# Cross-attention and feed-forward: row maxima from 32-row matmuls on the keys themselves, in two rounds

## The chip, the cores and the metric

The kernel runs on one core of one Trainium2 chip. The metric is the device time of one execution in microseconds (us). Three runs of the kernel before took 1159.07, 1160.04 and 1160.74 us, the median is 1160.04.

## The reference, cut to what matters

```python
# x (4, 2048, 512), context (4, 128, 384), 16 heads of 32
q = layernorm(x) @ w_q + b_q
k = context @ w_k + b_k
v = context @ w_v + b_v
scores = einsum('bqhd,bkhd->bhqk', q, k) / sqrt(32)
x = x + (softmax(scores) @ v) @ w_o + b_o
n = layernorm(x)
real = n @ cos(theta + theta_noise)
imag = n @ sin(phi + phi_noise)
x = x + sqrt(real * real + imag * imag)
```

## The kernel before, in words

The 8192 rows of `x` are cut into 32 tiles of `T = 256` rows (two sub-tiles `w` of 128 rows). A tile belongs to one of four batches and meets 128 keys in 16 heads. The heads are numbered by `g` (four groups, the column blocks of 128 of the projections) and `j` (the head inside the group, 32 rows of the array each).

The loop runs over steps `s`. In step `s` four tiles are at work at once: tile `s` is in attention and output projection, tile `s + 1` (`q_tile`) in its query projection and the search of its row maxima, tile `s + 2` (`t1`) in its first layer norm and transposes, tile `s - 1` (`ffn`) in its feed-forward. Each of the five engines has a program of its own, written out by hand, and takes its instructions in that order; semaphores join them. Nothing reorders the work.

Matrices that must be accurate are held as a high and a low part in the `F32R` type, and `product3` (L846) makes each product out of three matmuls. `feed_forward(0)` to `feed_forward(3)` are such products, 12 matmuls of 512 columns each: cosine and sine for `w = 0`, then for `w = 1`.

The softmax needs a row maximum before the exponential. It comes from a rough score (high parts only) and reaches the true scores as one more row of the stack `qstack` (row 96, `MAXROW`). The path of the maximum is this. TensorE multiplies 128 queries by `kmask`, a matrix of 128 rows and 512 columns which holds the keys of four heads on its block diagonal and zero elsewhere, so that one matmul gives the scores of four heads (`scores_for_max`, L947). There are 8 such matmuls in a step, numbered `i = 4 w + g`. They go round the four PSUM banks of `scores` and `values_sums`. VectorE reduces each bank to four maxima (`maxima`, L702). Two transposes bring the 16 maxima of each query into a row (L1014), ScalarE negates them into `negmax` (L591), and a DMA of SyncE's queue puts them into row 96 of `qstack` (L356). `pair_scores` (L886) of the next step waits for that.

ScalarE fills `kmask` anew for each tile with four copies of 32 rows out of `kstack` (L602), since the batch changes from tile to tile. `kstack` is filled once at the start by 12 DMAs, eight of them out of `kt_hi`, which then lies in the buffer of `att_t` (L320).

`row_stats` (L678), `x_stats` (L689 and L683) and `normalise` (L672) are the layer norms on VectorE; between the last two stand two small operations of GpSimd (L412, L414). `residual` (L695) adds the output projection to `xres`. `transposes` (L964) is TensorE's transpose of `xn`. The values' products (L896) are matmuls of 32 columns of weights, four side by side in the array (`tile_position=(0, HD * j)`).

Of the kernel before, what the change touches and what calls it, by code (L numbers as in the profile page):

```python
# [20 lines left out]
F32 = mybir.dt.float32  # L21
F32R = mybir.dt.float32r

P = 128
# [29 lines left out]
STACK_CONSTS = 2  # L54
# [64 lines left out]
def xattn_ffn(nc, x, ctx_768, w_q, b_q, w_k, b_k, w_v, b_v, w_o, b_o, theta, phi, theta_noise, phi_noise, out):  # L119
    with ExitStack() as stack:  # L120
# [27 lines left out]
        kmask = sb("kmask", [P, NG, HG, LK], F32R)  # L148
# [29 lines left out]
        kt_hi = att_t[:].rearrange("p a f t -> p (a f t)").rearrange("p (g b k) -> p g b k", g=NG, b=NB)  # L178
# [4 lines left out]
        scores = ps("scores", [P, 2, 2, T])  # L183


        values_sums = ps("values_sums", [P, 2, 2, T])
# [18 lines left out]
        khi_stacked = sem("khi_stacked")  # L205
# [31 lines left out]
        kmask_ready = sem("kmask_ready")  # L237
# [31 lines left out]

        def smax_bank(i):  # L270

            bank = (scores, values_sums)[i % 4 // 2][:, i % 2]
            return bank.rearrange("p a t -> p (a t)")
# [22 lines left out]
        def _(sp):  # L296
# [21 lines left out]
            for i, (part, loaded) in enumerate(((kt_hi, khi_stacked), (kt_hi, kstack_loaded), (kt_lo, kstack_loaded))):  # L318
                for j in range(HG):
                    sp.dma_start(kstack[HD * i:HD * (i + 1), j].bitcast(F32),  # L320
                                 part[HD * j:HD * (j + 1)].bitcast(F32)).then_inc(loaded, 16)
# [43 lines left out]
        def _(pool):  # L365
# [11 lines left out]
            pool.memset(kmask[:].bitcast(F32), 0.0).then_inc(stack_filled, 1)  # L377
# [23 lines left out]

            pool.wait_ge(stack_filled, STACK_CONSTS)
# [49 lines left out]
        def _(act):  # L452
# [34 lines left out]
            def step(s):  # L487
# [75 lines left out]
                if q_tile.exists:  # L563
                    wait(act, qstack_loaded, s, 16 * 3 * HG, 16 * 3 * HG)
                    wait(act, smax_mm, s, SUB * NG, SUB * NG)
# [28 lines left out]
                if is_step(s, FIRST):  # L594
                    transposed_hi(t1, xt1, TR1_BANK, tr1_mm, xt1_hi)
                    trig(2)
                    act.wait_ge(stack_filled, STACK_CONSTS)
                    act.wait_ge(khi_stacked, 16 * HG)
                if t1.exists:
                    wait(act, smax_mm, q_tile, SUB * NG, SUB * NG)  # L600
                    for j in range(HG):
                        last = act.activation(kmask[HD * j:HD * (j + 1), :, j, :],  # L602
                                              kstack[0:HD, j, :, t1.batch, :].bitcast(F32), ACT.Copy)
                    last.then_inc(kmask_ready, 1)
# [24 lines left out]
        def _(dve):  # L629
# [34 lines left out]
            def step(s):  # L664
# [33 lines left out]
                def maxima(some):  # L698
                    for i in some:
                        w, g = i // NG, i % NG  # L700
                        wait(dve, smax_mm, q_tile, SUB * NG, i + 1)
                        dve.tensor_reduce(rowmax[:, w].rearrange("p (j g) -> p g j", g=NG)[:, g],  # L702
                                          smax_bank(i).rearrange("p (j k) -> p j k", j=HG),
# [69 lines left out]
                if q_tile.exists:  # L773
# [3 lines left out]
                    maxima(range(2))  # L777
                if s.exists:
                    residual(1)
                if q_tile.exists:  # L780
                    maxima(range(2, 4))
# [6 lines left out]
                if q_tile.exists:  # L788
                    maxima(range(4, SUB * NG))
# [51 lines left out]
        def _(pe):  # L841
# [34 lines left out]
            def step(s):  # L876
# [42 lines left out]
                if is_step(s, 0):  # L919
                    pe.wait_ge(kstack_loaded, 16 * 2 * HG)  # L920
# [20 lines left out]
                def scores_for_max(some):  # L941

                    for i in some:
                        w, g = i // NG, i % NG
                        if i >= 4:
                            wait(pe, max_ready, q_tile, SUB * NG, i - 3)
                        pe.matmul(smax_bank(i), qt[:, 0, g, P * w:P * (w + 1)],  # L947
                                  kmask[:, g].rearrange("p j k -> p (j k)"), start=True, stop=True).then_inc(smax_mm, 1)
# [37 lines left out]
                if q_tile.exists:  # L986
                    wait(pe, kmask_ready, q_tile, 1, 1)
# [3 lines left out]
                    scores_for_max(range(4))  # L991
# [4 lines left out]
                if q_tile.exists:  # L996
# [70 lines left out]
```

## Time and profile before

| | |
|---|---|
| median of three runs | 1160.04 us |
| the profiled execution, its own time | 1162.34 us |
| its span, first to last instruction | 1160.5 us |
| TensorE matmuls busy | 1096.6 us (94%) |
| VectorE busy | 825.9 us (71%) |
| ScalarE busy | 644.8 us (56%) |
| GpSimd busy | 284.1 us (24%) |
| TensorE's mean granted clock | 0.98 |

The span runs from the first to the last instruction on the core; the execution's own time holds also what lies around it, 1.8 us here. Busy shares are means over the whole execution, with its start and its end. Matmul rows give a start and a duration with the filling and draining of the array, so that neighbours overlap: the pitch, from one start to the next, tells what a matmul costs.

### The profile page before, as it was taken

The numbers are of one execution on the slowest core, as the hardware profiler recorded it, in microseconds if no ns is written. First come the engines' busy times: TensorE is split into PE (matmuls) and PEld (weight loads), VectorE is DVE, ScalarE is ACT, GpSimd is POOL, SyncE is SP. The second block draws the span as 40 slices with busy tenths as digits, with TensorE's granted clock in tenths as the row PEclk, the third lists the DMA queues.
The fourth block names the chain that finished last, engine by engine and source line by source line (L and its number), as shares of the span: only waits on it lengthen the run. The fifth ranks groups of instructions, "written<-read, shape, count | busy, mean of one in ns | idle before, by whom it ended". The sixth has DMA issues, their size and how long they took to land.

```text
span 1160.5 us, 19757 instructions
## 1 busy us (share of the span) xinstructions
PE 1096.6 (94%) x7292; PEld 859.3 (74%) x7292; DVE 825.9 (71%) x1714; ACT 644.8 (56%) x1178; POOL 284.1 (24%) x304
## 2 busy tenths in 40 slices
PE   4767999999999999999999999999999999999997
PEld 2445877777777777777777777787777777777775
DVE  5796677777777776777777677677777777777653
ACT  3355455666555556655555666555566655555642
POOL 6483121222122112212211221222122212212211
PEclk8877999999999999999999999999999999999999
DMA  6932333222333331233333223333322233333210
GB/s 226 219 99 47 74 92 92 75 56 54 92 92 92 92 89 55 51 82 92 92 92 92 66 53 68 92 92 92 92 76 53 56 92 92 92 92 84 56 45 36
DMA packets 35550, 98.01 MB, mean 84 GB/s; under 512 B 9344, under 2 KB 10368, under 8 KB 35072
## 3 DMA queue, kind: packets, MB, share of 16 engines
q1 hardware_dynamic: 30992, 80.51, 26.5%
q10 hardware_dynamic: 4464, 16.25, 5.5%
q8 instruction: 58, 0.95, 0.4%
q14 instruction: 36, 0.29, 0.1%
HBM read 25.96 MB, written 16.78 MB: 37 GB/s over the span
## 4 chain that ended last, share of the span: by engine, by line
PE 76%; DVE 15%; ACT 3%; DMA 2%; issue 2%; POOL 1%; SPq 0%; POOLq 0%; ACTq 0%
PE gen L846 51%; PE values_sums L896 9%; PE scores L886 6%; DVE att_t L731 6%; PE gen L964 5%; PE scores L947 2%; PE values_sums L947 2%; DVE att L740 2%; DVE att_t L727 2%; DVE rden L744 2%; ACT rden L503 1%; DMA xres<-in_x_dram 1%; DVE att L748 1%; ACT rden L498 1%; DMA kstack<-att_t 1%
## 5 line engine op out<-in xcount | busy, mean ns | idle before, releaser
L511 ACT ACTIVATE squares<-gen 128x512 f32<-128x512 f32 x128 | 76.5, 598 | 343.1 <-PE gen L846 339.7
L846 PE MATMUL gen<-wo,att_t 128*128 128x512 f32 x768 | 193.9, 401 | 16.8 <-DVE att_t L731 16.8
L846 PEld LDWEIGHTS gen<-xt,wq 128*128 128x128 f32 x1536 | 186.0, 188 | 26.3 <-issue 26.3
L846 PE MATMUL gen<-xt,wq 128*128 128x256 f32 x1536 | 199.1, 285 | 0.0
L846 PE MATMUL gen<-wsin,xt 128*128 128x512 f32 x768 | 196.4, 399 | 0.0
L846 PE MATMUL gen<-wcos,xt 128*128 128x512 f32 x768 | 189.9, 396 | 2.5 <-DVE xt L718 1.7
L846 PEld LDWEIGHTS gen<-wo,att_t 128*128 128x128 f32 x768 | 142.6, 189 | 55.0 <-DVE att_t L731 20.7
L419 POOL TENSOR_TENSOR xres<-xres,squares 128x512 f32<-128x512 f32 x62 | 83.8, 1373 | 388.5 <-ACT squares L559 388.5
L846 PEld LDWEIGHTS gen<-wcos,xt 128*128 128x128 f32 x768 | 144.0, 188 | 38.2 <-DVE xt L718 2.0
L846 PEld LDWEIGHTS gen<-wsin,xt 128*128 128x128 f32 x768 | 140.0, 188 | 30.1
L493 ACT ACTIVATE probs<-scores 128x512 f32<-128x512 f32 x256 | 139.0, 599 | 18.4 <-PE scores L886 17.9
L412 POOL TENSOR_TENSOR vareps<-meanvar,eps 128x2 f32<-128x2 f32 x64 | 21.2, 331 | 443.2 <-DVE meanvar L683 443.2
L718 DVE TENSOR_TENSOR xt<-gen,xt 128x512 fp32r<-128x512 f32 x128 | 85.0, 685 | 52.3 <-ACT xt L522 52.0
L740 DVE TENSOR_TENSOR att<-values_sums,rden 128x256 f32<-128x256 f32 x128 | 54.1, 422 | 79.8 <-ACT rden L503 42.5
L886 PE MATMUL scores<-qstack,kstack 97*128 97x256 f32 x512 | 92.7, 304 | 2.9 <-DMA qstack<-negmax 2.6
L695 DVE TENSOR_TENSOR xres<-gen,xres 128x512 f32<-128x512 f32 x64 | 44.2, 691 | 71.9 <-PE gen L846 71.9
L672 DVE TENSOR_SCALAR xn<-xres,meanvar,rstd 128x512 f32<-128x512 f32 x128 | 69.8, 586 | 34.3 <-POOL rstd L414 34.3
L731 DVE TENSOR_TENSOR att_t<-att,att_t 128x256 fp32r<-128x256 f32 x128 | 86.5, 676 | 1.1
L886 PEld LDWEIGHTS scores<-qstack,kstack 97*128 97x128 f32 x512 | 71.3, 195 | 18.1 <-ACT probs L493 13.4
L896 PE MATMUL values_sums<-probs,v_sb 128*32 128x256 f32 x1024 | 83.0, 396 | 1.8 <-DVE att L748 1.8
L602 ACT ACTIVATE kmask<-kstack 32x512 fp32r<-32x512 f32 x128 | 80.2, 627 | 6.6 <-DMA kstack<-att_t 5.5
L702 DVE TENSOR_REDUCE rowmax<-values_sums 128x4 f32<-128x512 f32 x128 | 82.0, 683 | 0.0
(107 smaller groups left out, 1476.8 us busy)
## 6 DMA issues: line engine op xcount, KB each, us to landing
qstack<-qt SPq DMA_DIRECT2D x384, 128.0 KB, 5.0
xres<-in_x_dram ACTq DMA_DIRECT2D x31, 512.0 KB, 6.2
out_dram<-xres SPq DMA_DIRECT2D x31, 512.0 KB, 2.9
kstack<-att_t SPq DMA_DIRECT2D x8, 256.0 KB, 9.0
probs<-in_L_xattn_w_q_dram SPq DMA_DIRECT2D x1, 1024.0 KB, 7.2
probs<-in_L_xattn_w_o_dram SPq DMA_DIRECT2D x1, 1024.0 KB, 5.5
kstack<-xt SPq DMA_DIRECT2D x4, 256.0 KB, 10.1
probs<-in_ctx_dram SPq DMA_DIRECT2D x1, 768.0 KB, 4.6
```

The source lines that it names most:

```text
L419: pool.tensor_tensor(xres[:, done.batch, w], xres[:, done.batch, w], sq_real[:, w], ALU.add).then_inc(result_ready, 1)
L493: act.activation(probs[:, k % 4], scores[:, k % 2], ACT.Exp, scale=SCALE).then_inc(exp_done, 1)
L511: act.activation(sq_imag if u % 2 else sq_real[:, u // 2], gen[:, FFN_BANK[u], :], ACT.Square).then_inc(sq_done, 1)
L602: last = act.activation(kmask[HD * j:HD * (j + 1), :, j, :], kstack[0:HD, j, :, t1.batch, :].bitcast(F32), ACT.Copy)
L672: last = dve.tensor_scalar(xn[:, part, w], xres[:, tile.batch, w], meanvar[:, r, 0:1], rstd[:, r:r + 1], ALU.subtract, ALU.mult)
L702: dve.tensor_reduce(rowmax[:, w].rearrange("p (j g) -> p g j", g=NG)[:, g], smax_bank(i).rearrange("p (j k) -> p j k", j=HG), AX.X, ALU.ma ...
L718: dve.tensor_tensor(xt[:, 1, 2 * k:2 * k + 2].rearrange("p f t -> p (f t)"), gen[:, banks[k], :], xt[:, 0, 2 * k:2 * k + 2].rearrange("p f ...
L731: dve.tensor_tensor(att_t[:, 1, g], att[:, g % 2], att_t[:, 0, g].bitcast(F32), ALU.subtract).then_inc(att_ready, 1)
L740: dve.tensor_tensor(a, values_sums[:, g % 2, 1], r, ALU.mult).then_inc(newton_a, 1)
L846: last = pe.matmul(out_, left(a, f), right(b, f), start=(f == 0 and n == 0), stop=(f == FT - 1 and n == 2))
L886: last = pe.matmul(scores[:, k % 2, i], kstack[0:KROWS, j0 + i, g, tile.batch], qstack[0:KROWS, j0 + i, g], start=True, stop=True)
L896: last = pe.matmul(values_sums[HD * j:HD * (j + 1), g % 2, part], ones[:] if part else v_sb[:, s.batch, HD * h:HD * (h + 1)], probs[:, (2 ...
```

## The change

`kmask`, its memset, ScalarE's copies and their semaphores go. `kt_hi` gets a buffer of its own, of the size that `kmask` had, and stays alive. A score for the maxima is now the product of 32 rows of `qt` (one head) with 32 rows of `kt_hi`, 128 columns, at `tile_position=(HD * j, 0)`: head `j` of each group lies in its own 32 rows of the array and writes its own PSUM bank. A round for one sub-tile is 16 such matmuls, and there are two rounds in place of eight wide matmuls. `scores` and `values_sums` become views of one PSUM tensor `attention` with four banks. The first round stands between the two output projections as before. The second stands behind `feed_forward(0)` and waits for the four reductions of the first. `feed_forward(1)` is no longer cut in two around the transposes of the maxima. VectorE reduces all four banks of a round behind each other.

```diff
--- before.py
+++ after.py
@@ -145,7 +144,7 @@
         eps = sb("eps", [P, 2 * SUB])
-        kmask = sb("kmask", [P, NG, HG, LK], F32R)
+        kt_hi = sb("kt_hi", [P, NG, NB, LK], F32R)
         xres = sb("xres", [P, NB, SUB, D])
         xn = sb("xn", [P, 2, SUB, D])
         xt1 = sb("xt1", [P, 2, FT, T], F32R)
...
@@ -175,15 +174,13 @@
         angle_in = [(squares[:, 0:2], xres[:, 3], xres[:, 1], xn[:, 1])[i] for i in ANGLE_BUFFER]
-        kt_hi = att_t[:].rearrange("p a f t -> p (a f t)").rearrange("p (g b k) -> p g b k", g=NG, b=NB)
         kt_lo = xt2[:].rearrange("p a f t -> p (a f t)").rearrange("p (g b k) -> p g b k", g=NG, b=NB)
         gen = ps("gen", [P, 4, 512])
-        scores = ps("scores", [P, 2, 2, T])
-
-
-        values_sums = ps("values_sums", [P, 2, 2, T])
+        attention = ps("attention", [P, HG, 512])
+        scores = attention[:, 0:2].rearrange("p k (i t) -> p k i t", i=2)
+        values_sums = attention[:, 2:4].rearrange("p k (i t) -> p k i t", i=2)
         consts_made = sem("consts_made")
...
@@ -267,11 +262,6 @@
         def rows(w):
             return w.rearrange("(f p) n -> p f n", p=P)
-        def smax_bank(i):
-
-            bank = (scores, values_sums)[i % 4 // 2][:, i % 2]
-            return bank.rearrange("p a t -> p (a t)")
-
         block = stack.enter_context(nc.Block())
         def angle_source(c):
...
@@ -315,10 +305,10 @@
             sp.wait_ge(kthi_ready, NG)
             sp.wait_ge(ktlo_ready, NG)
-            for i, (part, loaded) in enumerate(((kt_hi, khi_stacked), (kt_hi, kstack_loaded), (kt_lo, kstack_loaded))):
+            for i, part in enumerate((kt_hi, kt_hi, kt_lo)):
                 for j in range(HG):
                     sp.dma_start(kstack[HD * i:HD * (i + 1), j].bitcast(F32),
-                                 part[HD * j:HD * (j + 1)].bitcast(F32)).then_inc(loaded, 16)
+                                 part[HD * j:HD * (j + 1)].bitcast(F32)).then_inc(kstack_loaded, 16)
             def step(s):
                 new, done, load = s + 1, s + -2, s + 2
...
@@ -374,7 +364,6 @@
             pool.wait_ge(consts_made, CONSTS)
             pool.memset(kstack[MAXROW:MAXROW + 1].bitcast(F32), 1.0).then_inc(stack_filled, 1)
             pool.wait_ge(stack_filled, 1)
-            pool.memset(kmask[:].bitcast(F32), 0.0).then_inc(stack_filled, 1)
             def add_noise(c):
                 pool.wait_ge(angle_loaded[c], 32)
...
@@ -398,8 +387,6 @@
                     pool.tensor_tensor(y, y, z, ALU.add).then_inc(pool_angle_step, 1)
                 pool.wait_ge(pool_angle_step, n + 9)
                 pool.tensor_scalar(y, y, -SIN_MAX - offset, SIN_MAX - offset, ALU.max, ALU.min).then_inc(pool_angle_step, 1)
-
-            pool.wait_ge(stack_filled, STACK_CONSTS)
             def step(s):
                 new, done = s + 2, s + -2
...
@@ -562,7 +549,7 @@
                         act.preload_act_table_set(EXP_LN_SET)
                 if q_tile.exists:
                     wait(act, qstack_loaded, s, 16 * 3 * HG, 16 * 3 * HG)
-                    wait(act, smax_mm, s, SUB * NG, SUB * NG)
+                    wait(act, smax_mm, s, SUB, SUB)
                     for k in range(2):
                         wait(act, q_mm, q_tile, 2, k + 1)
                         for i in range(2):
...
@@ -594,14 +581,6 @@
                 if is_step(s, FIRST):
                     transposed_hi(t1, xt1, TR1_BANK, tr1_mm, xt1_hi)
                     trig(2)
-                    act.wait_ge(stack_filled, STACK_CONSTS)
-                    act.wait_ge(khi_stacked, 16 * HG)
-                if t1.exists:
-                    wait(act, smax_mm, q_tile, SUB * NG, SUB * NG)
-                    for j in range(HG):
-                        last = act.activation(kmask[HD * j:HD * (j + 1), :, j, :],
-                                              kstack[0:HD, j, :, t1.batch, :].bitcast(F32), ACT.Copy)
-                    last.then_inc(kmask_ready, 1)
                 if ffn.exists:
                     square(2)
...
@@ -695,12 +674,11 @@
                     dve.tensor_tensor(xres[:, s.batch, w], gen[:, WO_BANK[w], :], xres[:, s.batch, w],
                                       ALU.add).then_inc(x2_ready, 1)
-                def maxima(some):
-                    for i in some:
-                        w, g = i // NG, i % NG
-                        wait(dve, smax_mm, q_tile, SUB * NG, i + 1)
-                        dve.tensor_reduce(rowmax[:, w].rearrange("p (j g) -> p g j", g=NG)[:, g],
-                                          smax_bank(i).rearrange("p (j k) -> p j k", j=HG),
+                def maxima(w):
+                    wait(dve, smax_mm, q_tile, SUB, w + 1)
+                    for j in range(HG):
+                        dve.tensor_reduce(rowmax[:, w, NG * j:NG * (j + 1)],
+                                          attention[:, j].rearrange("p (g k) -> p g k", g=NG),
                                           AX.X, ALU.max).then_inc(max_ready, 1)
                 def add_squares(w):
...
@@ -774,11 +752,10 @@
                     wait(dve, maxt_mm, s, 1, 1)
                     if is_step(s, FIRST + 1):
                         values_in(1)
-                    maxima(range(2))
+                    maxima(0)
                 if s.exists:
                     residual(1)
                 if q_tile.exists:
-                    maxima(range(2, 4))
                     if is_step(s, FIRST + 1):
                         trig_rest(3)
                         x_stats()
...
@@ -786,7 +763,7 @@
                 if s.exists:
                     row_stats(s, 1, 1, x2_ready, bn2_done)
                 if q_tile.exists:
-                    maxima(range(4, SUB * NG))
+                    maxima(1)
                     if is_step(s, FIRST + 1):
                         trig_rest(4)
                         values_in(3)
...
@@ -917,7 +894,8 @@
                 if is_step(s, 0):
-                    pe.wait_ge(kstack_loaded, 16 * 2 * HG)
+                    pe.wait_ge(stack_filled, 1)
+                    pe.wait_ge(kstack_loaded, 16 * 3 * HG)
                     pe.wait_ge(v_ready, NB)
                 if s.exists:
                     if not starts_early(s):
...
@@ -938,14 +916,16 @@
                     q_group(g)
                 if is_step(s, FIRST + 1):
                     v_product(1)
-                def scores_for_max(some):
-
-                    for i in some:
-                        w, g = i // NG, i % NG
-                        if i >= 4:
-                            wait(pe, max_ready, q_tile, SUB * NG, i - 3)
-                        pe.matmul(smax_bank(i), qt[:, 0, g, P * w:P * (w + 1)],
-                                  kmask[:, g].rearrange("p j k -> p (j k)"), start=True, stop=True).then_inc(smax_mm, 1)
+                def scores_for_max(w):
+
+                    wait(pe, max_ready, q_tile, SUB * HG, HG * w)
+                    for g in range(NG):
+                        for j in range(HG):
+                            rows_j = slice(HD * j, HD * (j + 1))
+                            last = pe.matmul(attention[:, j, LK * g:LK * (g + 1)], qt[rows_j, 0, g, P * w:P * (w + 1)],
+                                             kt_hi[rows_j, g, q_tile.batch], start=True, stop=True,
+                                             tile_position=(HD * j, 0))
+                    last.then_inc(smax_mm, 1)
                 def feed_forward(u, k_tiles=range(FT)):
                     w, weights = u // 2, wsin if u % 2 else wcos
...
@@ -984,37 +964,35 @@
                     wait(pe, xt2_ready, ffn, 2, 2)
                     output_projection(0)
                 if q_tile.exists:
-                    wait(pe, kmask_ready, q_tile, 1, 1)
+                    if is_step(q_tile, 0):
+                        pe.wait_ge(kthi_ready, NG)
                     wait(pe, q_hi, q_tile, 2, 2)
                     wait(pe, att_done, s, NG, NG)
                     wait(pe, exp_done, s, PAIRS, PAIRS)
-                    scores_for_max(range(4))
+                    scores_for_max(0)
                 if s.exists:
                     output_projection(1)
                 if is_step(s, FIRST + 1):
                     v_product(2)
-                if q_tile.exists:
-                    scores_for_max(range(4, 6))
-                    wait(pe, q_ready, q_tile, 2, 2)
                 if ffn.exists and q_tile.exists:
                     wait(pe, xt2_ready, ffn, 2, 2)
+                    wait(pe, q_ready, q_tile, 2, 1)
                     feed_forward(0)
                 if q_tile.exists:
-                    scores_for_max(range(6, SUB * NG))
+                    scores_for_max(1)
+                    wait(pe, q_ready, q_tile, 2, 2)
                 if is_step(s, FIRST + 1):
                     v_product(3)
                     pe.wait_ge(v_ready, 3)
                 if ffn.exists and q_tile.exists:
-                    feed_forward(1, range(FT - 1))
+                    feed_forward(1)
                 if q_tile.exists:
-                    wait(pe, max_ready, q_tile, SUB * NG, SUB * NG)
+                    wait(pe, max_ready, q_tile, SUB * HG, SUB * HG)
                     wait(pe, x2_ready, s, SUB, 1)
                     for w in range(SUB):
                         last = pe.transpose(gen[0:NH, MAXT_BANK, P * w:P * (w + 1)], rowmax[:, w], ident[:])
                     last.then_inc(maxt_mm, 1)
-                if ffn.exists and q_tile.exists:
-                    feed_forward(1, range(FT - 1, FT))
                 if ffn.exists:
                     wait(pe, x2_ready, s, SUB, SUB)
                     feed_forward(2)
```

On TensorE, in the middle of the program, these rows hold one step from the first output projection on (`L846` is `product3`, `L947` the scores for the maxima, `L1014` the transposes of the maxima, `L964` those of `xn`, `L886` the first scores of the next tile). Before:

```order
L846 MATMUL gen<-wo,att_t 128x512 x12
L947 MATMUL scores<-kmask,qt 128x512 x2
L947 MATMUL values_sums<-kmask,qt 128x512 x2
L846 MATMUL gen<-wo,att_t 128x512 x12
L947 MATMUL scores<-kmask,qt 128x512 x2
L846 MATMUL gen<-wcos,xt2 128x512 x12
L947 MATMUL values_sums<-kmask,qt 128x512 x2
L846 MATMUL gen<-wsin,xt2 128x512 x9
L1014 MATMUL gen<-ident,rowmax 16x128 x2
L846 MATMUL gen<-wsin,xt2 128x512 x3
L846 MATMUL gen<-wcos,xt2 128x512 x12
L964 MATMUL gen<-ident,xn 128x128 x8
```

The same place now (`L823` is `product3`, `L925` the scores for the maxima, `L994` and `L944` the two kinds of transposes):

```order
L823 MATMUL gen<-wo,att_t 128x512 x12
L925 MATMUL attention<-kt_hi,qt 128x128 x16
L823 MATMUL gen<-wo,att_t 128x512 x12
L823 MATMUL gen<-wcos,xt2 128x512 x12
L925 MATMUL attention<-kt_hi,qt 128x128 x16
L823 MATMUL gen<-wsin,xt2 128x512 x12
L994 MATMUL gen<-ident,rowmax 16x128 x2
L823 MATMUL gen<-wcos,xt2 128x512 x12
L944 MATMUL gen<-ident,xn 128x128 x8
```

Eight wide matmuls in three places became two blocks of 16 narrow ones. The last three matmuls of the sine product now stand ahead of the transposes of the maxima.

On VectorE, between the low part of the queries and the transposed `xt`, before (`L695` residual, `L678` row statistics, `L702` maxima, `L689` and `L683` statistics of the tile after next, `L672` its normalisation):

```order
L695 TENSOR_TENSOR xres<-gen,xres 128x512
L678 BN_STATS stats<-xres 128x6
L702 TENSOR_REDUCE rowmax<-scores 128x4 x2
L695 TENSOR_TENSOR xres<-gen,xres 128x512
L702 TENSOR_REDUCE rowmax<-values_sums 128x4 x2
L678 BN_STATS stats<-xres 128x6
L702 TENSOR_REDUCE rowmax<-scores 128x4 x2
L702 TENSOR_REDUCE rowmax<-values_sums 128x4 x2
L689 BN_STATS stats<-xres 128x6 x2
L683 BN_AGGR meanvar<-stats 128x2 x2
L672 TENSOR_SCALAR xn<-xres,meanvar,rstd 128x512 x2
```

The same place now:

```order
L674 TENSOR_TENSOR xres<-gen,xres 128x512
L657 BN_STATS stats<-xres 128x6
L680 TENSOR_REDUCE rowmax<-attention 128x4 x4
L674 TENSOR_TENSOR xres<-gen,xres 128x512
L657 BN_STATS stats<-xres 128x6
L680 TENSOR_REDUCE rowmax<-attention 128x4 x4
L668 BN_STATS stats<-xres 128x6 x2
L662 BN_AGGR meanvar<-stats 128x2 x2
L651 TENSOR_SCALAR xn<-xres,meanvar,rstd 128x512 x2
```

The eight reductions are the same in number and size. All four of the first round stand ahead of the second residual, and all four of the second stand behind one signal of TensorE and ahead of the statistics of the tile after next.

## Rows read from the trace of the kernel before

**Rows 1.** One step: us, busy of PE, PEld, DVE, ACT, POOL; clock, DMA share, GB/s.
```profile
625.17:658.78 33.61, 33.10 (x226) 26.29 (x227) 24.38 (x52) 19.55 (x38) 7.29 (x9) 1.00 0.31 79
```

**Rows 2.** TensorE in order of time, one step: start, length, operation, idle before.
```profile
617.54 0.64 PE L886 MATMUL scores<-qstack,kstack 97*128 97x256 f32 x4
618.11 0.64 PE L896 MATMUL values_sums<-probs,v_sb 128*32 128x256 f32 x8
618.57 0.61 PE L896 MATMUL values_sums<-probs,ones 128*32 128x256 f32 x8
...
619.58 0.61 PE L896 MATMUL values_sums<-probs,ones 128*32 128x256 f32 x8
620.12 4.54 PE L846 MATMUL gen<-xt,wq 128*128 128x256 f32 x36
625.17 3.06 PE L846 MATMUL gen<-wo,att_t 128*128 128x512 f32 x12 [0.51 <-DVE att_t L731]
628.07 0.63 PE L947 MATMUL scores<-kmask,qt 128*128 128x512 f32 x2
...
628.99 2.97 PE L846 MATMUL gen<-wo,att_t 128*128 128x512 f32 x12
631.80 0.63 PE L947 MATMUL scores<-kmask,qt 128*128 128x512 f32 x2
632.27 2.96 PE L846 MATMUL gen<-wcos,xt 128*128 128x512 f32 x12
635.07 0.63 PE L947 MATMUL values_sums<-kmask,qt 128*128 128x512 f32 x2
635.53 2.26 PE L846 MATMUL gen<-wsin,xt 128*128 128x512 f32 x9
637.63 0.38 PE L1014 MATMUL gen<-ident,rowmax 128*16 128x128 f32 x2
...
638.56 2.97 PE L846 MATMUL gen<-wcos,xt 128*128 128x512 f32 x12
641.36 1.04 PE L964 MATMUL gen<-ident,xn 128*128 128x128 f32 x8
```

**Rows 3.** The chain that ended last, a piece of it: start, length, work.
```profile
617.71 0.47 PE scores L886 x4
```

**Rows 4.** VectorE in order of time, same step.
```profile
628.34 0.69 DVE L695 TENSOR_TENSOR xres<-gen,xres 128x512 f32<-128x512 f32 x1 [1.03 <-PE gen L846]
...
634.40 1.27 DVE L702 TENSOR_REDUCE rowmax<-scores 128x4 f32<-128x512 f32 x2
...
639.50 1.00 DVE L672 TENSOR_SCALAR xn<-xres,meanvar,rstd 128x512 f32<-128x512 f32 x2 [1.16 <-POOL rstd L414]
...
644.14 1.16 DVE L672 TENSOR_SCALAR xn<-xres,meanvar,rstd 128x512 f32<-128x512 f32 x2
```

**Rows 5.** ScalarE and SyncE's queue in order of time, same step.
```profile
639.25 2.54 ACT L602 ACTIVATE kmask<-kstack 32x512 fp32r<-32x512 f32 x4
...
638.45 0.52 SPq L356 DMA_DIRECT2D qstack<-negmax  x1
```

**Rows 6.** DMA issues by line: count, KB each, us from issue to landing.
```profile
qstack<-negmax SPq DMA_DIRECT2D x32, 16.0 KB, 2.1
```

**Rows 7.** The chain that ended last, at the program's start.
```profile
33.75 9.26 DMA kstack<-att_t
...
43.20 12.78 DMA xres<-in_x_dram
...
56.00 1.30 DVE stats L689 x2
```

**Rows 8.** ScalarE and VectorE in order of time, at the start.
```profile
43.09 0.63 ACT L602 ACTIVATE kmask<-kstack 32x512 fp32r<-32x512 f32 x1 [5.48 <-DMA kstack<-att_t]
...
37.64 0.69 DVE L651 TENSOR_TENSOR wcos<-xres,wcos 128x512 fp32r<-128x512 f32 x1 [1.46 <-ACT wcos L466]
49.90 1.28 DVE L702 TENSOR_REDUCE rowmax<-values_sums 128x4 f32<-128x512 f32 x2
```

More of the change, by code:

```diff
@@ L53 @@
 CONSTS = 5
-STACK_CONSTS = 2
 Q_BANK, WO_BANK, FFN_BANK, MAXT_BANK, TR1_BANK, TR2_BANK = (0, 1), (2, 3), (0, 1, 3, 2), 2, (0, 1), (0, 3)
@@ L204, in xattn_ffn @@
         v_ready = sem("v_ready")
-        khi_stacked = sem("khi_stacked")
         kstack_loaded = sem("kstack_loaded")
@@ L236, in xattn_ffn @@
         qstack_loaded = sem("qstack_loaded")
-        kmask_ready = sem("kmask_ready")
         smax_mm = sem("smax_mm")
```

## The prediction

> **What bounds the kernel now.** I read the busy time by stretch first. A step in the middle lasts 33.61 us, TensorE's matmuls are busy in 33.10 of them, VectorE in 24.38, ScalarE in 19.55 [rows 1]. So TensorE sets the pace, and a microsecond on another engine is worth nothing unless TensorE comes to wait for it. TensorE in order of time shows its one real stop: 0.51 us ahead of the first output projection, for the low part of `att_t` [rows 2]. Behind it stands the part that the change rewrites, 625.17 to 641.36, without a stop. VectorE's rows of the same stretch say how near it is to being waited for: it ends the normalised `xn` of the tile after next at 639.50 + 1.00 = 640.50, and TensorE's transposes of it start at 641.36, a slack of 0.86 us [rows 2, 4]. That slack is what I follow below. The rows of the start show another regime: chains over DMAs, with TensorE waiting [rows 7, 8].
>
> **The price of the eight wide matmuls, removed.** Their blocks take 628.07 to 628.99, 631.80 to 632.27 and 635.07 to 635.53: 0.92 + 0.47 + 0.46 = 1.85 us a step [rows 2].
>
> **The price of a round, added.** No row shows a 32-row matmul, so I build one from the nearest. The values' matmuls use the array in four tiles side by side, eight records in 0.46 us, that is four tiles in 0.23 us [rows 2]: tiles do run together. Going in and out costs time. The four scores ahead take 0.47 us in the chain, but the values start 0.57 us behind them: 0.10 to go in [rows 2, 3]. The last eight records take 0.54 us to the next product instead of 0.46: 0.08 to go out. The first product after a stop takes 2.90 us (625.17 to 628.07), the one at 628.99 takes 2.81: about 0.10 for a first load of weights that nothing hides. A round pays that twice, for its own first weights (here the queries, 128 columns) and for the product behind it.
>
> Within the round each row tile needs new weights for every `g`. A transpose with 128 columns of weights and 128 columns of data has a pitch of (1.04 - 0.27) / 7 = 0.11 us, where 0.27 is the length of one such matmul (0.38 us for two at 637.63, less the pitch) [rows 2]. If four row tiles load and run together, a round has four such pitches, 0.44 us. Round: 0.10 + 0.10 + 0.44 + 0.08 + 0.10 = 0.82, say 0.83. That is 1.66 for two against 1.85: TensorE itself would gain 0.19 us a step. The upper bound of the pitch for working tiles is that of the values, 0.23 for four [rows 2]: if a 128-column matmul of this type is no faster than those of full precision, the round is 0.38 + 0.92 = 1.30, and the two cost 0.75 us more than the eight. Beyond that lies the case that the loads of the four row tiles go one behind the other, 16 x 0.11 = 1.76: a round of 2.14. The lower bound has no cost of going in and out: 0.44. I take 0.83, since both that load and that overlap are seen, each in its own row.
>
> The switching cost is weighed against the Trainium skill in sentences apart. It says (TensorEngine Tiling (Array Packing), Key Properties) that changing the tiling mode drains the engine, which the 0.10 and 0.08 us around the values agree with. TensorE: Matmul & The Clock Gate, section LDWEIGHTS, says that a load is priced by its columns, so that 32 rows of 128 columns cost what 128 rows do; by its 128 / 1.2 = 107 ns, the round would be as by my 0.11 us.
>
> **The wait that the new order makes.** I lay the step out from 628.07, where the rows of before still hold. Round one ends at 628.07 + 0.83 = 628.90, the second output projection (2.81) at 631.71, `feed_forward(0)` at 634.52, round two at 635.35. Its last four matmuls start at 634.52 + 0.20 + 3 x 0.11 = 635.05 and last up to 0.27. VectorE starts 0.11 us behind the end of a matmul (the first output projection ends at 625.17 + 3.06 = 628.23, `residual` starts at 628.34) [rows 2, 4], so at 635.43. Its first four reductions and the second residual and statistics are over by then (`residual` 0.69 and statistics of the same size to 629.7, two pairs of reductions at 1.27 to 632.2, then 1.4 us more) [rows 4].
>
> From there VectorE's order is fixed: four reductions, `x_stats`, GpSimd's two operations, `normalise`. The same instructions in the same order took 634.40 to 640.50 before, 6.10 us [rows 4]. They end at 641.53, and with 0.05 us for the signal TensorE starts its loads at 641.58; without their cover that counts as 641.68. TensorE on its own would be there much earlier: 635.35 + 2.81 (`feed_forward(1)`) + 0.23 (the maxima's transposes: 637.63 to 638.56 is 0.93, of which three matmuls of 0.234 are 0.70) + 2.81 = 641.20 [rows 2]. So the slack of 0.86 us becomes **a stop of 0.48 us**, and the step is 641.68 - 641.36 = +0.32 us. The reason: before, reductions five and six ran during `feed_forward(0)`, only seven and eight came late. Now four stand behind the late signal, a pair (1.27 us) more, and the three sine matmuls that gave them time (0.70 us) stand ahead of the maxima's transposes.
>
> Other waits in that stretch. The maxima's own transposes wait for the fourth reduction, at most 635.43 + 2 x 1.27 = 637.97 [rows 4], and TensorE is there at 635.35 + 2.81 = 638.16; weights are asked for 0.23 earlier: no stop, or up to 0.1, which the later stop takes in. From them to the first `pair_scores`, behind eight transposes, is 637.63 to 641.36 + 8 x 0.11 = 642.24 before and 0.70 less now, 3.9 us [rows 2]; the way of the maxima (0.38 to the end of the matmuls, 0.44 for ScalarE's copy up to the DMA's issue at 638.45, 2.1 to its landing) is 2.9 us [rows 2, 5, 6]: covered. ScalarE loses `kmask`'s 2.54 us [rows 5], which is off the path and gives VectorE's next inputs a little time at most. Against it, VectorE now trails TensorE by nearly 0.9 us more than before, so that its second `normalise`, which already runs slower than the first (1.16 us against 1.00) beside GpSimd's additions [rows 4], lies under them for longer, ahead of transposes that need it. I allow +0.05 us for that, from 0 to 0.15. The stop of 0.51 us for `att_t` stays.
>
> Steps with all of it (a tile in each of the three stages) are `s = 1` to 29. Sum: 29 x (0.32 + 0.05) = **+10.7 us**.
>
> **The start gains.** The 12 DMAs into `kstack` are issued from 31.8 us on. ScalarE waited 5.48 us for one of them before it could copy `kmask` at 43.09, and the load of the second `x` tile stands behind that wait in its queue: issued at 43.20, landed 12.78 us later, and VectorE's statistics start at 56.00, with four reductions stuck behind them [rows 7, 8]. Now that load only waits for the third cosine part, done at 37.64 + 0.69 = 38.33 [rows 8]. It is issued 4.8 us earlier; VectorE is free for it at about 51.8 (two reductions to 51.18, one more small operation) [rows 8], which is 4.2 us earlier. The queue of DMAs is full at that time, so the landing may not move by all of it: 0 to 4.2, I take **-4 us**. `kmask`'s memset (once) is hidden in GpSimd's start.
>
> **Sum.** Span 1160.5 + 10.7 - 4 = 1167.2 us; the profiled execution's own time is 1162.3, which is 2.3 over the median, so I add the 6.7 to the median 1160.04: **1167 us**.
>
> **Rivals.**
> - *A narrow matmul of this type runs at the values' pace* (four tiles in 0.23 us). For it: no row has this type under 256 columns, and packed tiles are only seen at that pace. Against it: with 256 and 512 columns the type is twice to four times as fast. The first round costs 0.47 more, the last four of the second start 0.36 later (three pitches of 0.23 for 0.11), and VectorE's late signal moves by both: 29 x (0.32 + 0.83 + 0.05) - 4 = +31, so 1191 us; half way to that pace gives 1179.
> - *The row tiles' loads do not overlap.* For it: 128 columns of weights per tile, where the values have 32. The first round costs 1.31 more and the last matmuls of the second start 1.32 later: 29 x (0.37 + 2.63) - 4 = +83, so 1243 us.
> - *Faster.* The round has no switching cost and takes 0.44 us: Then `feed_forward(0)` ends at 634.13, the last four start at 634.46, VectorE at 634.84, and its 6.10 us with signal and loads (0.15) give 641.09 for the transposes, 0.27 before those of now: 29 x (-0.27 + 0.05) - 4 = -10, so 1150 us. It is one mechanism at one place, how long TensorE takes to go in and out of row tiles. It decides below about 0.68 us a round: there the step is +0.14 us, and 29 of them are the start's 4 us. Against it stand the 0.10 and 0.08 us around the values.
> - *No change.* The second round is so cheap, or the start gains so much, that the two cancel: 1158 to 1162 us.
>
> **How the numbers follow.** The forecast (1163 to 1175 us) has 0.45, the values' pace or a part of it 0.22, loads in a row 0.06, faster 0.20, no change 0.07. The range reaches 3 us beyond the faster case and beyond the values' pace, 1147 to 1194, and leaves out the loads in a row and the tails. A difference of 0.2%, 2.3 us, is about what a measurement of this kernel can tell. Faster 0.20, same 0.07, slower 0.73.
>
> **What would show it.** In the profile after: 32 records of the 128-column scores a step, four starts within some 20 ns and 0.11 us from one four to the next; a round of 0.83 us from product to product; an idle time of TensorE of about 0.4 to 0.5 us ahead of the transposes of `xn`, put down to VectorE's `normalise`, in each step, where none was; a step of 33.9 to 34.0 us; the statistics of the second `x` tile at about 52 us instead of 56.00. I am wrong if the step is not longer, if the idle time stands elsewhere, or if the fours are 0.2 us or more apart.

## The result, and the profile after

Before 1159.55 us, after 1177.01 us (medians of four runs each), ratio 1.0156 with a 95% interval of 1.0129 to 1.0183. The forecast was 1167: slower was right, its size was not, +17.5 us instead of +7. The profiled execution took 1175.61 us, its span is 1173.8. The kernel before ran again beside every experiment, and the ratios below are to those runs; their medians lie between 1159.96 and 1160.68 us.

One step after, columns as in [rows 1]:

```profile
630.18:664.39 34.21, 33.21 (x250) 25.47 (x250) 25.38 (x52) 17.22 (x34) 7.56 (x9) 1.00 0.30 79
```

The step is 34.21 us against 33.61, +0.60, and 29 x 0.60 = 17.4 us is the whole difference of the medians. TensorE in order of time, as [rows 2]:

```profile
630.18 3.07 PE L823 MATMUL gen<-wo,att_t 128*128 128x512 f32 x12 [0.55 <-DVE att_t L709]
633.18 0.67 PE L925 MATMUL attention<-kt_hi,qt 32*128 32x128 f32 x16
633.78 3.07 PE L823 MATMUL gen<-wo,att_t 128*128 128x512 f32 x12
636.68 2.96 PE L823 MATMUL gen<-wcos,xt 128*128 128x512 f32 x12
639.57 0.67 PE L925 MATMUL attention<-kt_hi,qt 32*128 32x128 f32 x16
640.17 3.07 PE L823 MATMUL gen<-wsin,xt 128*128 128x512 f32 x12
643.08 0.38 PE L994 MATMUL gen<-ident,rowmax 128*16 128x128 f32 x2
643.21 3.05 PE L823 MATMUL gen<-wcos,xt 128*128 128x512 f32 x12
646.47 1.09 PE L944 MATMUL gen<-ident,xn 128*128 128x128 f32 x8 [0.21 <-DVE xn L651]
647.31 0.72 PE L863 MATMUL attention<-qstack,kstack 97*128 97x256 f32 x4
647.87 2.96 PE L823 MATMUL gen<-wsin,xt 128*128 128x512 f32 x12
651.08 1.09 PE L944 MATMUL gen<-ident,xn 128*128 128x128 f32 x8 [0.25 <-DVE xn L651]
```

Reckon each place from the start of the step's first output projection. The first transposes of `xn` start at 16.29 (before 641.36 - 625.17 = 16.19); their first weights are not covered, so that they take 0.05 us longer (0.84 us to the next scores, 0.79 before): +0.15. The second transposes start at 651.08 - 630.18 = 20.90, where the profile before has

```profile
645.52 1.04 PE L964 MATMUL gen<-ident,xn 128*128 128x128 f32 x8
```

at 645.52 - 625.17 = 20.35. They too take 0.05 us longer, 0.60 in all. So the first stop cost a quarter of the loss, 0.15 us, and the rest, 0.45 us, arose behind it. VectorE in order of time, as [rows 4]:

```profile
640.29 2.48 DVE L680 TENSOR_REDUCE rowmax<-attention 128x4 f32<-128x512 f32 x4 [1.80 <-PE attention L925]
645.41 1.00 DVE L651 TENSOR_SCALAR xn<-xres,meanvar,rstd 128x512 f32<-128x512 f32 x2 [1.16 <-POOL rstd L401]
647.85 1.29 DVE L696 TENSOR_TENSOR xt<-gen,xt 128x512 fp32r<-128x512 f32 x2 [0.71 <-ACT xt L509]
649.06 1.97 DVE L651 TENSOR_SCALAR xn<-xres,meanvar,rstd 128x512 f32<-128x512 f32 x2
```

The second `normalise` took 1.97 us where [rows 4] had 1.16. GpSimd in the same stretch:

```profile
647.92 2.82 POOL L423 TENSOR_TENSOR xres<-xres,bo_row 128x512 f32<-128x512 f32 x2
```

These are its additions of the output bias, up to 650.74; VectorE's pair ends at 651.03, behind them. Over 21 steps the durations of the normalisation's line, in ns as least, median and most, are:

```profile
L651 DVE TENSOR_SCALAR xn<-xres,meanvar,rstd x84: 536/544/1522, 303.0 to 991.7; 128x512 f32<-128x512 f32 x84
```

In the profile before, the most was 1001. There the additions of the same step were nearly over when the second `normalise` started at 644.14 [rows 4]:

```profile
642.02 2.54 POOL L436 TENSOR_TENSOR xres<-xres,bo_row 128x512 f32<-128x512 f32 x2
```

### The profile page after: what moved, and what is told of

Same layout as the page of the kernel before. It is cut to its first block, busy times and chain, and to the rows that moved or that the text cites. A ratio compares the mean times of both kernels' runs of the same rounds, so it can differ in the third digit from the quotient of the medians.

```text
span 1173.8 us, 21163 instructions
## 1 busy us (share of the span) xinstructions
PE 1099.4 (94%) x8060; PEld 834.1 (71%) x8060; DVE 853.2 (73%) x1714; ACT 569.8 (49%) x1050; POOL 288.8 (25%) x303
## 3 DMA queue, kind: packets, MB, share of 16 engines
q8 instruction: 64, 1.05, 0.4%
## 4 chain that ended last, share of the span: by engine, by line
PE 52%; DVE 35%; ACT 4%; issue 3%; DMA 3%; POOL 3%; SPq 0%; ACTq 0%; POOLq 0%; DVEq 0%
PE gen L823 31%; PE attention L873 8%; DVE xn L651 7%; DVE rowmax L680 7%; DVE att_t L709 6%; PE gen L944 5%; PE attention L863 5%; DVE xt L696 3%; PE attention L925 3%; DVE stats L668 3%; DVE att L718 2%; DVE att_t L705 2%; DVE rden L722 2%; POOL rstd L401 2%; ACT xt L509 2%
## 5 line engine op out<-in xcount | busy, mean ns | idle before, releaser
L823 PE MATMUL gen<-wo,att_t 128*128 128x512 f32 x768 | 195.9, 404 | 17.0 <-DVE att_t L709 17.0
L823 PEld LDWEIGHTS gen<-xt,wq 128*128 128x128 f32 x1536 | 185.0, 188 | 26.0 <-issue 26.0
L823 PE MATMUL gen<-xt,wq 128*128 128x256 f32 x1536 | 198.2, 285 | 0.0
L680 DVE TENSOR_REDUCE rowmax<-attention 128x4 f32<-128x512 f32 x256 | 158.4, 681 | 54.1 <-PE attention L925 54.1
L823 PE MATMUL gen<-wcos,xt 128*128 128x512 f32 x768 | 192.4, 399 | 2.5 <-DVE xt L696 1.7
L823 PE MATMUL gen<-wsin,xt 128*128 128x512 f32 x768 | 192.8, 399 | 0.0
L823 PEld LDWEIGHTS gen<-wo,att_t 128*128 128x128 f32 x768 | 139.4, 188 | 54.7 <-DVE att_t L709 21.6
L823 PEld LDWEIGHTS gen<-wcos,xt 128*128 128x128 f32 x768 | 141.7, 188 | 36.4 <-DVE xt L696 2.0
L823 PEld LDWEIGHTS gen<-wsin,xt 128*128 128x128 f32 x768 | 139.9, 188 | 31.5
L480 ACT ACTIVATE probs<-attention 128x512 f32<-128x512 f32 x256 | 138.6, 596 | 21.2 <-PE attention L863 20.7
L651 DVE TENSOR_SCALAR xn<-xres,meanvar,rstd 128x512 f32<-128x512 f32 x128 | 92.4, 764 | 34.7 <-POOL rstd L401 34.7
L718 DVE TENSOR_TENSOR att<-attention,rden 128x256 f32<-128x256 f32 x128 | 54.0, 422 | 82.9 <-ACT rden L490 81.6
L863 PE MATMUL attention<-qstack,kstack 97*128 97x256 f32 x512 | 92.3, 303 | 5.6 <-DMA qstack<-negmax 5.3
L944 PE MATMUL gen<-ident,xn 128*128 128x128 f32 x512 | 72.4, 286 | 19.0 <-DVE xn L651 19.0
L423 POOL TENSOR_TENSOR xres<-xres,bo_row 128x512 f32<-128x512 f32 x64 | 89.9, 1429 | 0.0
L944 PEld LDWEIGHTS gen<-ident,xn 128*128 128x128 f32 x512 | 57.4, 145 | 45.8 <-DVE xn L651 45.0
L509 ACT ACTIVATE xt<-gen 128x512 fp32r<-128x512 f32 x128 | 72.7, 593 | 28.3 <-PE gen L944 28.3
```

The lines of the kernel that those rows point to most:

```text
L423: last = pool.tensor_tensor(xres[:, new.batch, w], xres[:, new.batch, w], bo_row[:], ALU.add)
L480: act.activation(probs[:, k % 4], scores[:, k % 2], ACT.Exp, scale=SCALE).then_inc(exp_done, 1)
L509: act.activation(xt[:, 0, 2 * k:2 * k + 2].rearrange("p f t -> p (f t)"), gen[:, banks[k], :], ACT.Copy).then_inc(ready, 1)
L651: last = dve.tensor_scalar(xn[:, part, w], xres[:, tile.batch, w], meanvar[:, r, 0:1], rstd[:, r:r + 1], ALU.subtract, ALU.mult)
L680: dve.tensor_reduce(rowmax[:, w, NG * j:NG * (j + 1)], attention[:, j].rearrange("p (g k) -> p g k", g=NG), AX.X, ALU.max).then_inc(max_re ...
L823: last = pe.matmul(out_, left(a, f), right(b, f), start=(f == 0 and n == 0), stop=(f == FT - 1 and n == 2))
```

## The experiments

**The sine product cut again.**

```diff
-                    feed_forward(1)
+                    feed_forward(1, range(FT - 1))
 ...
                     last.then_inc(maxt_mm, 1)
+                if ffn.exists and q_tile.exists:
+                    feed_forward(1, range(FT - 1, FT))
```

> The kernel after, with the last three matmuls of the sine product moved back behind the transposes of the maxima. My theory: the step of 34.21 us is set by VectorE's chain from the second round's signal to the first transposes of xn (TensorE stops 0.21 us there) and by VectorE's second normalise, which waits for GpSimd's additions (TensorE stops 0.25 us there). Moving 0.70 us of matmuls within the stretch between signal and stop changes neither: step within 0.1 us of 34.21, whole time as after, 1174 to 1179 us. Rival: the cut of the sine product was what hid the wait for the maxima, so putting it back gives 0.2 us or more a step: 1170 us or less.

1182.39 us, ratio 1.0193 (1.0170 to 1.0217), step 34.40 us: slower, which neither side expected. TensorE now waits at the maxima:

```profile
646.82 0.39 PE L994 MATMUL gen<-ident,rowmax 128*16 128x128 f32 x2 [0.30 <-DVE rowmax L680]
650.55 1.03 PE L944 MATMUL gen<-ident,xn 128*128 128x128 f32 x8
655.24 1.09 PE L944 MATMUL gen<-ident,xn 128*128 128x128 f32 x8 [0.36 <-DVE xn L651]
```

Moved behind the maxima's transposes, the three matmuls no longer cover the last reduction. They cover the first `xn` instead, and its stop is gone; the stop ahead of the second one grew. With the late signal, either place has its stop.

**The second round earlier.**

```diff
-                    feed_forward(0)
+                    feed_forward(0, range(2))
                 if q_tile.exists:
                     scores_for_max(1)
+                if ffn.exists and q_tile.exists:
+                    feed_forward(0, range(2, FT))
```

> The kernel after, with the second round in the middle of the first feed-forward product (behind six of its twelve matmuls). My theory: the late signal is the whole loss. It comes 1.4 us earlier, VectorE ends xn 0.7 us or more ahead of TensorE again, both stops go, and the rounds, which cost TensorE about 0.80 us each against 0.92 for four wide matmuls, leave a step of 33.35 us: whole time 1160 - 4 - 30 x 0.26 = 1148 us, faster than both. Rival: row tiles cost more than the rows of a round show, or the stops have another cause: step 33.6 us or more, 1156 us or more.

1150.91 us, ratio 0.9926 (0.9898 to 0.9953). The step is 33.34 us, and both stops are gone:

```profile
618.46:651.80 33.34, 32.79 (x251) 25.64 (x251) 24.48 (x52) 17.04 (x34) 7.29 (x9) 1.00 0.30 81
```
```profile
626.46 0.67 PE L925 MATMUL attention<-kt_hi,qt 32*128 32x128 f32 x16
627.05 1.67 PE L823 MATMUL gen<-wcos,xt 128*128 128x512 f32 x6
...
634.39 1.04 PE L944 MATMUL gen<-ident,xn 128*128 128x128 f32 x8
...
638.55 1.03 PE L944 MATMUL gen<-ident,xn 128*128 128x128 f32 x8
```

So the narrow rounds are a gain of 0.27 us a step, and only the place of the second one loses. The step came out at 33.34 where 33.35 was expected, the time at 1151 where 1148 was: the start did not give its 4 us, see below.

**GpSimd's bias additions later.**

```diff
                     wait(pool, xn1_ready, new, 1, 1)
+                    if s.exists:
+                        wait(pool, xn2_ready, s, 1, 1)
```

> The kernel after, but GpSimd adds the output bias to the tile after next only once VectorE's second normalise is done. My theory: the normalise took 1.97 us instead of 1.16 because it stands beside these additions; without them it takes 1.0 to 1.2, the stop ahead of the second transposes (0.25 us and the loads of weights behind it) goes, the stop of 0.21 us ahead of the first stays: step 33.75 to 33.85 us, whole time about 1164. Rival: VectorE is late at the second normalise for what stands ahead of it: the normalise starts at the same place, the step stays over 34.1, 1174 us or more.

1162.23 us, ratio 1.0021 (1.0007 to 1.0036), step 33.74 us. The first stop stays, the second goes:

```profile
639.22 1.09 PE L946 MATMUL gen<-ident,xn 128*128 128x128 f32 x8 [0.21 <-DVE xn L653]
643.42 1.03 PE L946 MATMUL gen<-ident,xn 128*128 128x128 f32 x8
```
```profile
641.81 0.99 DVE L653 TENSOR_SCALAR xn<-xres,meanvar,rstd 128x512 f32<-128x512 f32 x2
```

All instances of the operation now lie between 537 and 547 ns. (The meeting has moved to `add_squares`, 1.77 us at 644.25 where it took 0.69, but TensorE does not stop for that.)

```profile
L653 DVE TENSOR_SCALAR xn<-xres,meanvar,rstd x84: 537/541/547, 300.7 to 979.7; 128x512 f32<-128x512 f32 x84
```

The meeting with GpSimd is worth 34.21 - 33.74 = 0.47 us a step, the larger part of the loss.

**The wide matmuls in the new order**, from the kernel before: `scores_for_max(range(4))`, then `range(4, 8)` behind `feed_forward(0)`, the sine product in one piece, `maxima(range(4))` ahead of the second residual.

```diff
-                    scores_for_max(range(4, 6))
...
-                    scores_for_max(range(6, SUB * NG))
+                    scores_for_max(range(4, SUB * NG))
...
-                    feed_forward(1, range(FT - 1))
+                    feed_forward(1)
```

> The kernel before with its wide matmuls and its mask, but in the order of the change: four, then four behind the first feed-forward product, the sine product in one piece. My theory: the order is what costs. TensorE's own work is unchanged, the first signal of the second four comes some 0.1 us earlier than that of a narrow round, so nearly no stop ahead of the first transposes, but VectorE trails as in the kernel after and its second normalise meets GpSimd's additions: step 33.9 to 34.1 us, whole time 1169 to 1175. Rival: the narrow rounds cost, the order is free: step 33.6 us, 1160.

1174.87 us, ratio 1.0124 (1.0107 to 1.0142), step 34.16 us, a little over the expected range. With mask and wide matmuls the order alone costs 0.55 us a step. Its one new stop is the second:

```profile
644.95 1.04 PE L963 MATMUL gen<-ident,xn 128*128 128x128 f32 x8
649.62 1.09 PE L963 MATMUL gen<-ident,xn 128*128 128x128 f32 x8 [0.35 <-DVE xn L672]
```

**The same, with the bias additions later** (the two lines of the third experiment).

> The wide matmuls in the order of the change (step 34.16 us), with GpSimd's bias additions held until VectorE's second normalise is done. My theory: the one stop that this order made with wide matmuls, 0.35 us ahead of the second transposes and the uncovered loads behind it, comes from the meeting of that normalise with the additions. It goes, and the step is 33.6 to 33.7 us, whole time 1160 to 1162, as before the change. Rival: VectorE is simply late there by its amount of work; then the step stays above 33.9 us, 1169 or more.

1160.70 us, ratio 1.0007 (0.9991 to 1.0023), step 33.60 us, that of the kernel before. The second `normalise`:

```profile
643.37 0.99 DVE L674 TENSOR_SCALAR xn<-xres,meanvar,rstd 128x512 f32<-128x512 f32 x2
```

With wide matmuls, the order loses by nothing but this meeting.

**The start's wait put back**: the first four DMAs into `kstack` signal `khi_stacked` again.

```diff
                     trig(2)
+                    act.wait_ge(khi_stacked, 16 * HG)
```

> The kernel after, with ScalarE waiting again for the first four DMAs into kstack ahead of the second tile's load, as it did when it copied the mask. My theory: the change gains 4.4 us at the start (first output projection at full step length at 124.08 us before, against 119.71) only because that wait is gone, so it comes back: the load is issued near 43 us, the first wide round starts 3 to 5 us later than in the kernel after, the steps stay at 34.21 us, whole time 1180 to 1182 us. Rival: the start is set by how full the DMA queues are, so an earlier issue lands hardly earlier: less than 1 us.

1179.13 us, ratio 1.0165 (1.0138 to 1.0191), span 1177.8: 4.0 us over that of the kernel after in the profiled executions, 2.1 in the medians. Too little to decide, so both kernels ran again, side by side in five rounds.

> The kernel after once more, on the chip and in the rounds of the next one, to put a size to the start in the timed runs and not only in one profiled execution each. If the start's gain of 4.4 us holds in every run, the difference to the kernel before is 29 or 30 x 0.60 - 4.4 = 13 to 14 us; if it belongs to single executions, up to 18 us.

> The kernel after with ScalarE's wait for the first kstack DMAs at the start put back, once more, beside the kernel after itself. The profiled executions stood 4.0 us apart, the medians of different calls 2.1 us. My theory of the start gives 4 us between the two medians here; if the start varies from run to run by as much as it gains, it is 0 to 2 us.

The kernel after took 1177.92 us, ratio 1.0161 (1.0136 to 1.0185), the one with the wait 1176.77, ratio 1.0146 (1.0124 to 1.0168). The start gains nothing that can be measured, and my theory of it fell. The chain of the kernel after shows where the time went, beside [rows 7]:

```profile
38.16 14.94 DMA xres<-in_x_dram
...
53.12 1.30 DVE stats L668 x2
...
59.13 7.79 DMA qstack<-negmax
```

The `x` tile was asked for 5.0 us earlier, its statistics came 2.9 us earlier, and so did `negmax`. But then the DMA of `negmax` took 7.79 us, where the kernel with the wait back, in its second execution, shows this:

```profile
62.08 4.50 DMA qstack<-negmax
```

and the kernel before shows this:

```profile
62.01 5.12 DMA qstack<-negmax
```

In all five profiled executions (before, after twice, wait back twice) it landed between 66.58 and 67.64 us, whenever it was issued, and from 57 to 66 us the DMA engines are busy all the time both before and after. The first scores of the kernel with the wait back, in that execution, started at 66.72 us, those of the kernel after at 67.06 and, run again, 67.43. From there to the steady state single executions differ by up to 4 us: the first output projection of the next step started at 116.75, 119.83 (after, twice), 120.70 and 118.61 us (wait back, twice). That is the spread which I took for a gain when I read 4.4 us out of one execution of each kernel. In these stretches the granted clock changes between its full and its half level (mean 0.85 from 66 to 121 us in the profile after, 0.78 before).

**GpSimd's result additions later**, to see the same meeting at another place: ahead of the first output projection, where the last subtraction for `att_t` takes 1.47 us and TensorE stops for it. In the kernel with the early second round:

```profile
650.27 1.47 DVE L709 TENSOR_TENSOR att_t<-att,att_t 128x256 fp32r<-128x256 f32 x1
```
```profile
650.18 2.71 POOL L406 TENSOR_TENSOR xres<-xres,squares 128x512 f32<-128x512 f32 x2 [12.83 <-ACT squares L546]
```

First on that kernel:

```diff
                     wait(pool, root_ready, done, SUB, SUB)
+                    if s.exists:
+                        wait(pool, att_ready, s, NG, NG)
```

> Narrow rounds with the second in the middle of the first feed-forward product (step 33.34 us), and GpSimd adds the finished roots to xres only once the low part of att_t is done. The last att_t subtraction takes 1.47 us beside these additions where the others take 0.42, and TensorE stops 0.55 us for it. If the same meeting of GpSimd and VectorE is the cause, the subtraction takes 0.42, the stop goes, the step is 32.7 to 32.85 us and the whole time about 1133 to 1136 us. Rival: the length of that subtraction has another cause, or the additions then meet the low part of the queries or the residual and give it back: step over 33.2, 1147 or more.

1129.79 us, ratio 0.9741 (0.9720 to 0.9762), most steps 32.54 us. The subtraction and TensorE behind it:

```profile
638.35 0.43 DVE L711 TENSOR_TENSOR att_t<-att,att_t 128x256 fp32r<-128x256 f32 x1
```
```profile
639.17 2.98 PE L825 MATMUL gen<-wo,att_t 128*128 128x512 f32 x12
```

Then on the kernel before, without any of the change.

> The kernel before, with only that one wait of GpSimd added (roots added once att_t is done). If the meeting of the two engines is the cause of the one stop that the kernel before has (0.51 us), the step goes from 33.61 to 33.0 to 33.1 us and the whole time to 1142 to 1145 us. Rival: no gain or a new stop at the maxima or the first transposes: 1157 or more.

1141.36 us, ratio 0.9842 (0.9819 to 0.9865). Most steps take 32.8 us. The subtraction:

```profile
646.18 0.42 DVE L733 TENSOR_TENSOR att_t<-att,att_t 128x256 fp32r<-128x256 f32 x1
```

In these steps both gain more than was expected, 0.8 us where the stop was 0.5: `att_t` is ready 1.05 us earlier, and the projection's first weights are covered again. A few steps give it back: of 30, the longest takes 34.21 us in the first kernel and 34.37 in the second. The semaphore has a price. With the early round, the load of the next `x` tile is issued 5.20 us into the step instead of 4.00, and in the step of 34.21 us VectorE stands 2.07 us until it has landed. Over 21 steps such waits come to 4.6 us in five places, against 0.2 us in one without the semaphore.

## Why the prediction was wrong, point by point

- **The price of a round** held: 0.60 us from its first matmul to the next product in the rows after, and with the 0.10 on either side 0.80 (forecast 0.83). Row tiles load and run together: 16 matmuls in 0.67 us, of which the last alone is 0.27, leave 0.40 for the starts of four groups. The second starts 0.16 us behind the first, the third and fourth 0.11 behind the one ahead, and the four matmuls inside a group start within 20 ns. TensorE alone gains, as was said; the early round shows 0.27 us a step, forecast 0.19. The rivals of the values' pace and of loads in a row are out, although half the values' pace had been priced at 1179, near the measured time.
- **The late signal and the stop at the first transposes** came as described, and where. VectorE got the signal 10.11 us into the step, forecast 10.26, and needed 6.12 us, as before (6.10). The stop and its uncovered load added 0.15 us, not 0.32: the signal came 0.15 us sooner than forecast, and half of the first load of weights was still covered.
- **The step that failed is the allowance of 0.05 us for the second `normalise`**, 0 to 0.15, where it cost 0.45. I had named it: VectorE trails more, the operation lies under GpSimd's additions. But I read 1.16 us against 1.00 as slower work over a share of the time. It was waiting. In the profile before, it started 0.4 us ahead of the additions' end (642.02 + 2.54 = 644.56) and so could wait no longer. After, the held one of the pair stood in front of nearly a whole addition (1.3 us). The held one ends 0.28 to 0.29 us behind the additions, however early it started: it took 0.71 us in the profile before, 1.11 with the wide matmuls in the new order and 1.52 after, with its start 0.42, 0.83 and 1.2 us ahead of the additions' end. The two experiments with GpSimd's wait show it, one with narrow and one with wide matmuls: the operation back at 0.99 us, the second stop gone, 0.47 and 0.56 us a step. So the larger part of the idle time stood ahead of the second transposes, where the prediction had none.
- **The start's -4 us** failed as well. I had followed VectorE's side and left the next DMA out, which was issued 2.9 us earlier into DMA engines as busy as before and landed 0.2 us earlier. That term made the forecast smaller still.
- With 0.15 + 0.45 in place of 0.32 + 0.05 and nothing for the start, the sum is 29 x 0.60 = 17.4 us. The rival that ended faster priced the switch at nothing; the switch is there (0.10 us each way). What made a faster kernel was not a cheaper round but an earlier one.

The Trainium skill, SBUF — State Buffer, section Who interferes with whom, states what the rows here add up to: VectorE and GpSimd share a pair of ports as an exclusive lock for a whole instruction, whoever comes first, and an instruction with one input in SBUF can take it too in its two-port modes, one with two inputs when GpSimd reads. The trace agrees in both forms: the second of the normalisations took 1.52 us instead of 0.54, the subtraction 1.47 instead of 0.42. By that rule the cost of moving VectorE against GpSimd is not the overlap but the rest of the other's instruction, here at most the 1.3 us of one addition.

## What to carry to other kernels

A move on the bound engine shifts the others against each other. List which operations of VectorE then lie under a long one of GpSimd, and price each by how long the other still runs, not by a share. A duration that is about three times that of its sisters in the same trace (1.52 against 0.54, 1.47 against 0.42) can be a wait in disguise, as both were here, and one semaphore on the engine with slack can be worth more than the change at hand: 1129.79 us for the narrow rounds, well placed, with GpSimd held back once, although the later loads then made a few steps long. And a gain at the start, with the DMA queues full, wants more than one execution of each kernel before it is believed.

## What the runs showed of the hardware that was not expected

- Four row tiles of 32 rows with weights of 128 columns start within 20 ns of each other. The second four follow 0.16 us behind the first, the others 0.11 us apart, the pitch of the 128-column transposes, in a type that no row before showed under 256 columns.
- VectorE's `TENSOR_SCALAR` of 128x512 took 0.54 us alone and up to 1.52 beside GpSimd's addition, while the subtraction that reads `gen` (PSUM) and one buffer took 1.29 us for two under the same additions and, in the third experiment, without them.
- A `negmax` DMA of 16 KB takes 2.1 us in the steady state and 4.5 to 8.7 at the start.
